# GpSimd adds epsilon ahead of its own power, a shorter warm-up, a last chunk in three pieces, and new orders on all engines, in a tuned Macaron block

## What was changed

Epsilon moves from DVE (`moments`, line 132) to POOL, right ahead of the power: 25 operations on at most four numbers a partition, for both feed-forwards, the rest of chunk 0 and the attention. The warm-up is 11 matmuls ahead of `lead` instead of 19 in three groups. The last chunk's addition and output go in three pieces, tiles 0 and 1, tile 2, tile 3, of which the last two are accumulated in banks of their own; the third piece's output is issued by ACT. And all five order strings are new.

```diff
-WARM_UP = (11, 4, 4)
+WARM_UP = 11
+LAST = [slice(0, 2), slice(2, 3), slice(3, 4)]
 ORDER = {
     "sp": (
-        "rows.1 put.4 rows.2 land.4 put.5 put.6 rows.3 land.5 land.6 aput.0 put.7 aland.0 land.7 aput.1 aput.2 "
+        "rows.1 rows.2 put.4 put.5 land.4 land.5 put.6 rows.3 land.6 put.7 land.7 aput.0 aput.1 aland.0 aland.1 "
...
-def moments(dve, i, bst, mv, veps, s_bst, s_mv, s_veps, tiles=range(NT)):
+def moments(dve, i, bst, mv, s_bst, s_mv, tiles=range(NT)):
     dve.wait_ge(s_bst, i + 1)
     for n in tiles:
         ins = dve.bn_aggr(mv[:, i, n], bst[:, i, n])
     ins.then_inc(s_mv, 1)
-    dve.wait_ge(s_mv, i + 1)
-    own = slice(tiles[0], tiles[-1] + 1)
-    dve.tensor_scalar(veps[:, i, own], mv[:, i, own, 1], LN_EPS, None, ALU.add).then_inc(s_veps, 1)
...
+        def y_of(f, n):
+            return [ps_y[f % 2], ps_y[f % 2], ps_g, ps_r][n] if f == FC - 1 else ps_y[f % 2]
...
-                    parts = 2 if c == CHUNKS - 1 else 1
-                    for h in range(parts):
-                        tiles = slice(NT // parts * h, NT // parts * (h + 1))
+                    for h, tiles in enumerate(LAST[:-1] if c == CHUNKS - 1 else [slice(0, NT)]):
                         sp.wait_ge(s_x3, c + h + 1)
                         sp.dma_start(chunk_of(out, c)[:, tiles], X[:, c, tiles]).then_inc(s_out, 16)
-            sp.wait_ge(s_out, 16 * (CHUNKS + 1))
+            sp.wait_ge(s_out, 16 * (CHUNKS - 1 + len(LAST)))
...
+                    pool.wait_ge(s_mv, i + 1)
+                    pool.tensor_scalar(veps[:, i, own], mv[:, i, own, 1], LN_EPS, None, ALU.add).then_inc(s_veps, 1)
                     pool.wait_ge(s_veps, i + 1)
                     pool.tensor_tensor(rstd[:, i, own], veps[:, i, own], mhalf[:, own], ALU.pow).then_inc(s_rstd, 1)
...
+                if stage == "last":
+                    act.wait_ge(s_x3, CHUNKS - 1 + len(LAST))
+                    act.dma_start(chunk_of(out, CHUNKS - 1)[:, LAST[-1]], X[:, CHUNKS - 1, LAST[-1]]).then_inc(s_out, 16)
...
-                    parts = 2 if f == FC - 1 else 1
-                    for h in range(parts):
-                        tiles, part = NT // parts, TOK // parts
-                        dve.wait_ge(s_d, NT * f + tiles * (h + 1))
-                        dve.tensor_tensor(flat(X[:, to, tiles * h:tiles * (h + 1)]),
-                                          (ps_g if h == 1 else ps_y[f % 2])[:, part * h:part * (h + 1)],
-                                          flat(X[:, to, tiles * h:tiles * (h + 1)]), ALU.add).then_inc(
-                            s_x1 if f < CHUNKS else s_x3, 1)
+                    for tiles in LAST if f == FC - 1 else [slice(0, NT)]:
+                        dve.wait_ge(s_d, NT * f + tiles.stop)
+                        dve.tensor_tensor(flat(X[:, to, tiles]), y_of(f, tiles.start)[:, D * tiles.start:D * tiles.stop],
+                                          flat(X[:, to, tiles]), ALU.add).then_inc(s_x1 if f < CHUNKS else s_x3, 1)
...
-                if stage == "warm up":
-                    if i[1] == 0:
-                        pe.wait_ge(k_id, 1)
-                    for n in range(WARM_UP[i[1]]):
-                        pe.matmul(ps_h[1][:, 0:P], ident[:], ident[:], start=True, stop=True)
...
                 if stage == "lead":
+                    pe.wait_ge(k_id, 1)
+                    for n in range(WARM_UP):
+                        pe.matmul(ps_h[1][:, 0:P], ident[:], ident[:], start=True, stop=True)
                     pe.wait_ge(s_xn, 1)
                     pe.transpose(lead[:, 0:P], xn[:, 0, 0], ident[:]).then_inc(s_lead, 1)
...
+                    if f == FC - 1 and n == 2:
+                        pe.wait_ge(s_x2, CHUNKS)
+                        pe.wait_ge(m_gs, NB)
+                    y = y_of(f, n)
```

More of the change, by code:

```diff
@@ L412, in _ @@
                 if stage == "rest":
+                    pool.wait_ge(r_mv, 1)
+                    pool.tensor_scalar(veps[:, 0, 1:], mv[:, 0, 1:, 1], LN_EPS, None, ALU.add).then_inc(r_veps, 1)
                     pool.wait_ge(r_veps, 1)
@@ L415, in _ @@
                 if stage == "astats":
+                    pool.wait_ge(a_mv, i + 1)
+                    pool.tensor_scalar(aveps[:, i], amv[:, i, :, 1], LN_EPS, None, ALU.add).then_inc(a_veps, 1)
                     pool.wait_ge(a_veps, i + 1)
@@ L587, in _ @@
                 if stage == "moments":
-                    moments(dve, i, bst, mv, veps, s_bst, s_mv, s_veps, range(1 if i == 0 else NT))
+                    moments(dve, i, bst, mv, s_bst, s_mv, range(1 if i == 0 else NT))
                 if stage == "norm":
@@ L596, in _ @@
                     stats(dve, 0, X[:, 0], bst, r_bst, range(1, NT))
-                    moments(dve, 0, bst, mv, veps, r_bst, r_mv, r_veps, range(1, NT))
+                    moments(dve, 0, bst, mv, r_bst, r_mv, range(1, NT))
                 if stage == "rest norm":
@@ L614, in _ @@
                 if stage == "amoments":
-                    moments(dve, i, abst, amv, aveps, a_bst, a_mv, a_veps)
+                    moments(dve, i, abst, amv, a_bst, a_mv)
                 if stage == "turn":
@@ L800, in _ @@
                         wait(pe, s_x3, f - 1 - CHUNKS)
-                    y = ps_g if f == FC - 1 and n >= NT // 2 else ps_y[f % 2]
+                    if f == FC - 1 and n == 2:
+                        pe.wait_ge(s_x2, CHUNKS)
+                        pe.wait_ge(m_gs, NB)
+                    y = y_of(f, n)
                     for j in range(HB):
```

## The program it belongs to

```python
x = x + 0.5 * ffn(layernorm(x))          # x: (4, 1024, 128) float32
x = x + attn(layernorm(x))
x = x + 0.5 * ffn(layernorm(x))

def layernorm(x, eps=1e-5):              # over the last axis
    return (x - mean(x)) / sqrt(var(x) + eps)

def ffn(x):                              # W1: (512, 128), W2: (128, 512)
    lt = x[:, 1:17]; even, odd = lt[:, ::2], lt[:, 1::2]
    m1 = outer(even[:, :4], odd[:, :4])  # one (512, 128) matrix per batch
    m2 = outer(even[:, 4:], odd[:, 4:])  # one (128, 512) matrix per batch
    h = gelu(x @ (W1 + scale * m1).T + b1)
    return h @ (W2 + scale * m2).T + b2

def attn(x):                             # 16 heads of 8
    q, k, v = (x @ W.T + b for W, b in ((Wq, bq), (Wk, bk), (Wv, bv)))
    f = lambda t: exp((t / sqrt(8)) @ R - 0.5 * sum((t / sqrt(8))**2))   # per head
    kv = sum over tokens of f(k) x v
    return ((f(q) @ kv) / (sum(f(q)) + 1e-8)) @ Wo.T + bo
```

## Baseline

| | |
|---|---|
| median of 3 runs | 170.51 us (170.51 to 171.67) |
| the profiled execution | 170.79 us, its span 169.0 us |
| PE, PEld | 160.3 us (95% of the span), 141.7 us (84%) |
| DVE, ACT, POOL | 136.8 us (81%), 124.3 us (74%), 83.5 us (49%) |
| DMA | 19.55 MB, mean 116 GB/s |

### One profiled run, no edit

The page is one execution under the profiler, slowest core; times in us unless marked ns, Lnnn a source line. Parts: engine busy times, 40 slices in busy tenths (PEclk is TensorE's granted clock), DMA queues, the critical chain, the costliest instruction groups (busy, mean ns, idle before and its releaser), DMA issues.

```text
span 169.0 us, 3429 instructions
## 1 busy us (share of the span) xinstructions
PE 160.3 (95%) x1052; PEld 141.7 (84%) x1052; DVE 136.8 (81%) x442; ACT 124.3 (74%) x249; POOL 83.5 (49%) x101
## 2 busy tenths in 40 slices
PE   6997999999999999899999998899999999999993
PEld 6975898989798999577988786788997899899893
DVE  1799988899899948989999999999997679943121
ACT  3299958987968497699959768989898575756320
POOL 5345527319814898948972880882760039100000
PEclk9999999999999999999999999999999999999999
DMA  4990417066430144421331161423236616036403
GB/s 107 321 285 7 127 64 186 22 198 160 170 81 4 64 141 169 132 59 50 138 98 30 64 190 67 113 71 105 87 126 206 189 45 186 2 123 192 124 21 103
DMA packets 31409, 19.55 MB, mean 116 GB/s; under 512 B 2608, under 2 KB 28448, under 8 KB 31392
## 3 DMA queue, kind: packets, MB, share of 16 engines
q1 hardware_dynamic: 31104, 19.34, 38.4%
q10 hardware_dynamic: 288, 0.00, 0.1%
HBM read 11.94 MB, written 7.40 MB: 114 GB/s over the span
## 4 chain that ended last, share of the span: by engine, by line
PE 75%; DVE 8%; ACT 7%; issue 5%; DMA 2%; POOL 1%; DVEq 0%; ACTq 0%; POOLq 0%
PE quad L804 33%; PE quad L788 9%; PE quad L789 8%; PE quad L790 8%; PE quad L821 3%; PE quad L823 3%; PE quad L822 3%; PE ps_t L858 3%; ACT xn L480 3%; PE ps_g L839 2%; DMA scale<-in_rows_dram 2%; ACT gl L520 2%; PE ps_g L804 1%; DVE ex L706 1%; PE ps_r L828 1%
## 5 line engine op out<-in xcount | busy, mean ns | idle before, releaser
L804 PEld LDWEIGHTS quad<-w2e,gl 128*128 128x128 f32 x496 | 60.2, 192 | 3.2 <-ACT gl L520 0.4
L804 PE MATMUL quad<-w2e,gl 128*128 128x128 f32 x496 | 60.8, 275 | 0.0
L520 ACT ACTIVATE gl<-quad,cols 128x512 f32<-128x512 f32 x64 | 42.6, 682 | 16.6 <-PE quad L790 15.5
L411 POOL TENSOR_TENSOR rstd<-veps,mhalf 128x4 f32<-128x4 f32 (+1 forms) x16 | 16.6, 1043 | 29.1 <-DVE veps L132 29.0
L788 PE MATMUL quad<-xh,w1h 128*128 128x512 f32 x64 | 28.5, 445 | 0.4 <-ACT gl L520 0.2
L480 ACT ACTIVATE xn<-X,nmr,rstd 128x128 f32<-128x128 f32 x61 | 25.0, 486 | 3.5 <-DVE nmr L592 3.5
L789 PE MATMUL quad<-xl,w1h 128*128 128x512 f32 x64 | 25.2, 394 | 0.0
L790 PE MATMUL quad<-xh,w1l 128*128 128x512 f32 x64 | 25.2, 393 | 0.0
L432 POOL TENSOR_TENSOR X<-X,b2h 128x512 f32<-128x512 f32 x16 | 20.6, 1305 | 1.1 <-issue 1.1
L690 DVE TENSOR_TENSOR X<-quad,X 128x512 f32<-128x512 f32 (+1 forms) x16 | 10.7, 672 | 11.7 <-PE quad L804 11.7
L788 PEld LDWEIGHTS quad<-xh,w1h 128*128 128x128 f32 x64 | 12.2, 190 | 2.9 <-issue 1.2
(11 more groups left out here) (105 smaller groups left out, 281.6 us busy)
## 6 DMA issues: line engine op xcount, KB each, us to landing
ev<-token_rows SPq DMA_DIRECT2D x7, 512.0 KB, 4.1
folded<-tq SPq DMA_DIRECT2D x12, 256.0 KB, 2.0
land<-folded SPq DMA_DIRECT2D x48, 64.0 KB, 2.2
folded<-atq SPq DMA_DIRECT2D x8, 256.0 KB, 2.0
aland<-folded SPq DMA_DIRECT2D x32, 64.0 KB, 2.1
X<-in_x_dram SPq DMA_DIRECT2D x7, 256.0 KB, 5.5
out_dram<-X SPq DMA_DIRECT2D x7, 256.0 KB, 2.6
w1t<-in_w1t_dram SPq DMA_DIRECT2D x1, 256.0 KB, 3.5
```

Source lines behind the costliest of these rows:

```text
L411: pool.tensor_tensor(rstd[:, i, own], veps[:, i, own], mhalf[:, own], ALU.pow).then_inc(s_rstd, 1)
L520: act.activation(gl[:, f % 2, j], ps_h[j % 2], ACT.Gelu, bias=cols[:, j:j + 1]).then_inc(s_gelu, 1)
L804: ins = pe.matmul(y[:, n * P:(n + 1) * P], gl[:, f % 2, j, n * P:(n + 1) * P], w2e[:, f // PER_B % 2, j], start=(j == 0), stop=(j == HB - 1))
```

## Expected

TensorE, at work 95% of the span, bounds the kernel; only start, gaps and tail can move. Terms -0.5 - 0.5 - 0.3 - 0.3 = -1.6 us take 170.79 to 169.2 us, 168.9 us for the median; range 166.6 to 171.3 us.

## Timing with the edit

New time over old: 0.9913, so faster.

The changed kernel takes **168.88 us** (median of 20 runs, 168.22 to 170.63) against 170.71 us for the kernel before on the same chip (20 runs): ratio **0.9913**, 95% interval [0.9889, 0.9938], 0.9% faster. I had forecast 168.9 us. Medians here are of all executions, while ratios leave out those that took over 1.5% longer than the fastest of their kernel. The profiled execution took 168.41 us, its span is 166.7 us.

The account below looks back on a forecast made before the run.

Parts of the forecast that it names:

- The head: Up to the first `up`: shorter warm-up and new VectorE order start it at 10.5 instead of 11.11 us; -0.5 us.
- the 22 records: Head: the eleven warm-up matmuls on TensorE, 18 at half pace, take 4.5 us and end at 6.1 us.
- The first feed-forward stage: Chunk 5's earlier landing and transposing chunks 4 to 6 in one go remove two TensorE gaps; -0.5 us.
- The attention: 66.8 to 116 us: VectorE's savings against ScalarE's moved normalisations and small waits; -0.3 us, bounds -2.0 and +3.3 us.
- one of the two is exposed: Attention: of the moved normalisations of chunks 6 and 7 on ScalarE, one holds VectorE, costing 1.64 us; the other is covered.
- the 2.05 us: Attention: epsilon sums and held sums leaving VectorE, 1.4 us, and its idle time before head sums, 0.65 us.
- The second stage: Second feed-forward: more of it ahead of the last attention products, but its first Gelu needs the table load; 0 us.
- The tail: End: last addition of 128 columns, -0.13 us, and output of 64 KB, -0.2 us; -0.3 us, between 0 and -0.5 us.
- Only the ends move: Rival: late first nmr eats the head, attention comes out even, landing and tail leave -0.8 us; 169.7 to 170.0 us; chance 0.15.
- Gains stay: Rival, attention: both moved normalisations are covered, giving -2.3 us instead of -0.3 us; 166.9 us; chance 0.22.
- The clock falls: Rival, head: TensorE idles from 8.8 to 10.5 us, its clock drops, costing 2.1 us; 171.0 us; chance 0.07.
- ScalarE holds the attention: Rival, attention: both moved normalisations are exposed, costing 3.3 us, and the 0.3 us is not gained; 172.5 us; chance 0.08.

Follow-up runs that it names:

- e5_land5: Kernel before with chunk 5's read-back (land.5) ahead of chunk 6's put and rows.3 in SyncE's order; 174.47 us, ratio 1.0182.
- e3_tail: Kernel before with only the last chunk's addition and output in three pieces, the third output from ScalarE; 170.56 us, ratio 0.999.
- e10_nmr: e1_eps with six of VectorE's scalings each one step later, behind a step that does not need them; 170.64 us, ratio 1.0009 against the kernel before.
- e8_anorm: Changed kernel with the normalisations of attention chunks 6 and 7 back at their old places in ScalarE's order; 173.9 us, ratio 1.019 against the kernel before.
- e1_eps: Kernel before with only the epsilon addition moved to GpSimd, all orders old; 171.75 us, ratio 1.0065.
- e2_orders: Changed kernel with epsilon back on VectorE; new orders, short warm-up and three-piece end kept; 171.71 us, ratio 1.0059 against the kernel before.
- e4_warm15: Changed kernel with 15 warm-up matmuls ahead of lead instead of 11; 169.85 us, ratio 0.995 against the kernel before.
- e9_land8: e1_eps with chunk 8's landing (land.8) ahead of rows.4 in SyncE's order; 172.69 us, ratio 1.0127 against the kernel before.
- b1_back: Changed kernel with the back of the attention reordered on ScalarE, VectorE and SyncE; 174.64 us, ratio 1.0173 against the kernel before.
- e6_exp61: Changed kernel with exp.6.1 moved right behind the copy after gram.5 in ScalarE's order; 170.02 us, ratio 0.9944 against the kernel before.
- b2_head: b1_back with first_w1l.2 ahead of stats.4 and first_w1l.3 ahead of stats.5 in VectorE's head; 173.66 us, ratio 1.0168 against the kernel before.
- e7_warm4: Changed kernel with 4 warm-up matmuls instead of 11; 171.13 us, ratio 0.9983 against the kernel before.

## Afterwards

### Why the prediction was right, step by step

**The head: right** (-0.70 + 0.20 = -0.50 us, as forecast), in mechanism and size. Mis-sized were two pieces without consequence: the 22 records end at 5.67 us, not 6.1, and the addition took 0.23 us on GpSimd, not 0.19, with 0.09 us to the power behind it. From the end of the aggregation to the end of the power it is 1.44 us in the changed kernel where GpSimd is free, against 1.29 us before: 0.15 us longer, not the 0.07 us of the prediction. Profiles differ by when the inputs land: the first `up` lies between 11.09 and 11.75 us in the kernels with the old head, between 10.27 and 10.96 us in those with the new head and 11 warm-up matmuls.
By GPSIMD Engine Reference, section 8 (Key points), of the Trainium skill, which calls VectorE about twice as fast, the addition is estimated at 2 x 0.17 = 0.34 us; the trace has 0.23.

**The first feed-forward stage: size too small (-0.91 for -0.5 us), cause open in part.** I named land.5's place in SyncE's queue and, beside it, the transposition of three chunks in one go. e5_land5 shows that the place alone costs 1.8%; that the second is what helps is argued, not tested. The size leans on one execution: in e3_tail and e10_nmr, which keep the old queue, ScalarE does not wait for chunk 5 at all, and the stage has 0.51 and 0.32 us of gaps instead of 0.91. All eight profiles with the new orders have none.

**The attention: right in the sum (-0.28 for -0.3 us), wrong in the mechanism.** The step that failed is "one of the two is exposed": none is, and e8_anorm shows that the old places would not fit the new order. What the two profiles show in its place: ahead of the stage `mix.2.1` (105.75 us before, 101.59 us now) the gaps fell from 3.57 to 2.64 us, 0.93 us and not the 2.05 us that I had counted as gain; from that stage on they grew from 2.61 to 3.26 us, with a wait for `exp.6.1` (1.42 us, 1.69 us against the matmul pace) and 0.45 us at `up.8.0` in place of shorter gaps. That the sum agrees is chance. I had also taken the relief of VectorE as worth its length by itself. e1_eps says no: in an order made for the old path, the power that now ends 0.15 us later (0.3 us where GpSimd itself is behind, by the addition and the hand-over) stands right ahead of its scaling, VectorE waits, and the relief is gone; e10_nmr gives 0.6% back by moving six scalings. That e10_nmr only draws level with the kernel before suggests that the freed time needs an order that uses it. e2_orders shows that the new orders need the time freed: with them the same move that cost 0.6% in the old orders is worth 1.5%.

**The second stage: not forecast (-0.42 us).** The kernel before has one gap of 0.41 us at 130.6 us, the changed kernel none there. No run tells why.

**The tail: right** (-0.38 for -0.3 us; e3_tail has -0.38 too).

**The rivals.** "Only the ends move" is out by the profiles, in which head and first stage gave 1.4 us. "Gains stay" failed at `gram.6`. "The clock falls" did not happen in the profiled execution of the changed kernel: TensorE waited 1.53 us ahead of the first `up`, and the matmuls behind it go 0.23 us apart at a granted clock of 1.00. It did happen in others: of the 20 executions 12, all with a mean granted clock of 1.00, took 168.22 to 169.22 us; the other 8 took 169.89 to 170.63 us, and 7 of these have a mean of 0.98 or 0.99. In the kernel before, 5 of the 85 executions measured beside the experiments are at 0.99 (rounded), and in e4_warm15 none of 12. No trace shows where the clock fell in those of the changed kernel. This makes the exact hit of 168.9 us luck in part: the profiled execution gained 2.4 us where I had summed up 1.6, and the executions with the lower clock drew the median back. "ScalarE holds the attention" came in a milder form: at the other end of the attention, and for 1.4 us.

### What to carry to other kernels

An operation moved to another engine shortens one engine's list and can lengthen a path: where the lists are fixed orders, look at every consumer that stands right behind the moved result, and move it back a step, before judging the move. A removed wait is worth what the next limit leaves of it: ahead of `up.8.0` three reorderings moved the wait, not the end, because ScalarE's table load and Gelus stood behind. And one transfer moved ahead in a full queue makes the next one late: e5_land5, e9_land8 and b1_back all lost more by the second transfer than the first had cost.

### What the hardware showed that I had not expected

**VectorE operations held until a GpSimd operation ends.** In the kernel before 12 VectorE operations took over 0.2 us more than the median of their kind, 9.8 us in all; in the changed kernel 4, 2.4 us. That, and 25 sums of 0.17 us, make up about the 11.2 us by which VectorE's busy time fell. e10_nmr, with the move of epsilon but nearly the old orders, still has 11, 9.2 us: the new orders removed them, not the move. Each of the twelve overlaps a GpSimd operation of 128x512, mostly a two-input addition to `X`. Eleven of the twelve end within 0.2 us of it. The kernel before, VectorE and then GpSimd (a row is a merged group):

```profile
139.15 1.23 DVE L592 SCALAR_TENSOR_TENSOR nmr<-mv,rstd 128x4 f32<-128x4 f32 x1
140.30 0.68 DVE L690 TENSOR_TENSOR X<-quad,X 128x512 f32<-128x512 f32 x1
140.90 3.79 DVE L676 SCALAR_TENSOR_TENSOR w2e<-ev,od,w2t 128x128 f32<-128x128 f32 x4
```

```profile
139.09 5.09 POOL L432 TENSOR_TENSOR X<-X,b2h 128x512 f32<-128x512 f32 x4
```

The nmr has a median of 0.16 us there and took 1.23, to 140.38 us; the first of the four additions ends at 139.09 + 5.09 / 4 = 140.36 us. Three of the four `w2e` then end 0.16 us behind the end of an addition each. SBUF — State Buffer, section "SBUF: two separate sides", of the Trainium skill says that VectorE operations with two SBUF inputs and GpSimd's share a port pair, and that whichever starts first keeps it for the whole instruction; the rows of `nmr` and `w2e` agree. Three of the twelve, additions of epsilon, read one tile only, so that statement does not cover them. It was not tested by a run of its own.

**The clock.** After waits of TensorE of 1.42 and 1.53 us (changed kernel) and 1.95 us (e9_land8) the granted clock stayed at 1.00, the 2.4 GHz level. After 1.92 us (e6_exp61), 2.35 us (e5_land5), 2.41 us (e8_anorm) and 2.93 us (b2_head) it fell for the next matmuls, which went 0.43 us apart instead of 0.23, the 1.2 GHz level. The length of the wait alone does not decide: in e7_warm4 the changed kernel's wait at `gram.6`, 1.41 us long there, was followed by the fall (first row the wait, second the window behind it):

```profile
110.16 1.16 PE L846 MATMUL ps_g<-qk,xa 128*128 128x128 f32 x8 [1.41 <-ACT qk L542]
```

```profile
111.60:115.00 3.40, 3.40 (x11) 2.83 (x12) 3.40 (x14) 3.07 (x4) 1.64 (x3) 0.51 0.46 129
```

The windows of e6_exp61, before and after the wait's end:

```profile
106.00:109.00 3.00, 1.12 (x11) 0.93 (x8) 2.86 (x8) 2.10 (x5) 0.00 (x0) 1.00 0.49 172
109.00:112.50 3.50, 3.46 (x12) 3.02 (x13) 3.50 (x14) 3.05 (x4) 1.63 (x3) 0.59 0.55 133
```

In e6_exp61 four matmuls of 512 columns went 0.2 us further apart and eight records of 128 columns 0.1 us, together 1.6 us (in e5_land5 and e8_anorm 1.5 and 1.4 us), which comes on top of the wait: that is why a wait of 2 to 3 us cost these kernels so much. TensorE: Matmul & The Clock Gate, Part 1, of the Trainium skill says that the clock falls back with idleness; these runs show it.

**A long issue beside an instruction load.** In e1_eps SyncE's issue of a 64 KB landing at 97.97 us took 2.73 us (0.43 us is usual); a 16 KB packet of instructions started at 98.05 us and took 2.48 us. That may be part of chunk 8's late landing in that one execution. It is no single case: in the 14 profiles, 16 issues after the first 12 us took over 1 us, and all 16 overlap a 16 KB packet of instructions, among them three in the kernel before (1.31, 1.36 and 1.83 us at 36.07, 116.09 and 134.88 us). Nothing here tests which causes which.
